# Macaron block on one core: x loaded first and half of it transposed on TensorE, statistics on VectorE, spare banks in attention's last cycle, output stores on two queues

## The chip, the cores and the metric

One core of a Trainium2 chip runs the whole program. The metric is the device time of one execution in microseconds (us), over several executions; the profile is of one more execution.

## The reference

x has 4 sequences of 512 tokens of width 128, all in 32-bit floats. The layer is feed-forward, attention, feed-forward, each on the layer-normalised rows and added back:

```python
x = x + 0.5 * ffn(layernorm(x))
x = x + attn(layernorm(x))
x = x + 0.5 * ffn(layernorm(x))

# ffn: top-1 of 8 experts
probs = softmax(xt @ w_router);  sel = argmax(probs);  wgt = max(probs)
y = relu(xt @ w1[sel] + b1[sel]) @ w2[sel] + b2[sel]       # 128 -> 512 -> 128
out = wgt * y

# attn: a linear recurrence along the sequence, 16 heads of 8
q = x @ Wq.T;  v = x @ Wv.T;  lam = sigmoid(beta)           # one lam per head
state[s] = lam * state[s-1] + v[s]
y = layernorm(q * state) * ln_gamma + ln_beta
out = (y * silu(x @ Wg.T)) @ Wo.T
```

## The kernel before

The 2048 tokens are 16 row tiles of 128, in four groups (one sequence each). X holds the rows in SBUF, token on the partition, with eight more columns for router logits. XT holds the transposed rows by group. Every engine has its program written out by hand, in order; engines meet only through semaphores.

**Head.** SyncE (SP) issues all loads on its queue: constants CST, the transposed x in two halves (XT), half-precision constants HALF, x in two halves (X), then the weights W1, W2 and B2. TensorE warms up on zeros (`keep_warm`), multiplies XT by the router (`route`, one call a group, into `logit_bank`), and `choose_first` on VectorE picks the expert of each token, two groups at a time. Layer-norm statistics are made group by group: `ln_stats` on VectorE for groups 0, 1 and 2, `last_stats` on ScalarE for group 3. `rsqrt_x` on GpSimd makes the reciprocal root, `normalise` on ScalarE writes XN, and `store_xn` sends it to memory. `routing` on VectorE turns the choice into a slot for each token, with `slot_table` on TensorE (rank matmuls, 28 keep-warm matmuls, 16 matmuls that sort token numbers by slot into `row_of_slot`, keep-warm again).

**Feed-forward.** There are 23 slot tiles (NJ) of 128 tokens with one expert each. GpSimd gathers each tile's normalised rows from memory (`gather`, which waits for `row_of_slot` and for all four stores of XN). TensorE transposes a tile (`turn`), multiplies by the first expert matrix (`up`, line 473) and the second (`down`, line 483); ScalarE makes the relu (`hidden`), VectorE copies the weights and adds the bias (`finish`, line 768). `store_y` on SP sends each tile to memory, `gather_back` on GpSimd fetches the rows of a row tile as soon as the slot tiles that can hold them are stored, and `combine` on VectorE adds them to X.

**Attention** runs in four cycles b, one a group. TensorE transposes XN (`open_`), ScalarE evacuates it to XT, TensorE projects v, q and the gate. VectorE scans v (`scan`, from bank psV), multiplies by q (`times_q`, from psQ); TensorE centres (`centre`, psD); ScalarE squares and VectorE applies the gate. `route_part` adds this input's part of the second routing's logits, `token_variance` sums the squares, `out_beta` and `out_gamma` multiply by the output matrix; the result lies in psB, psC and psS. psS (line 161) holds four things: the last row tile's two products, the router part and the variance. `add_beta` and `add_gamma` on VectorE add all into X; they count `x2_sb` and `s_free`. `row_sums` and `ln_aggr` make the statistics of the third layer norm for groups 0 to 2, `last_stats` on ScalarE those of group 3, after both counters are full.

**Tail.** The last feed-forward's `combine_out` finishes X tile by tile, and `store_out` on SP writes the output in four pieces.

Of the kernel before, what the change touches and what calls it, by code (L numbers as in the profile page):

```python
# [5 lines left out]
ALU = mybir.AluOpType  # L6
# [14 lines left out]
E = 8  # L21
# [28 lines left out]
def program(nc, x, xt, w1, b2, w2, attn, const, half, out):  # L50
    with ExitStack() as ctx:
# [110 lines left out]

        def turn_bank(b):
            return psT if b else psD

# [9 lines left out]
        x_in, xt_in = sems("x_in", 2), sems("xt_in", 2)  # L175
# [30 lines left out]
        vy_ps, vy_sb, ry_sb, o_ps = sem("vy_ps"), sem("vy_sb"), sem("ry_sb"), sem("o_ps")  # L206
# [5 lines left out]
        def _(sp):  # L212
            def load_xt(u):
                sp.dma_start(XT[:, 2 * u:2 * u + 2, :].rearrange("p g n -> p (g n)"),
                             xt[:, 2 * u * SEQ:(2 * u + 2) * SEQ]).then_inc(xt_in[u], 16)

            def load_x(u):
                c = slice(2 * u * TG, (2 * u + 2) * TG)
                sp.dma_start(X[:, c, 0:H], x_rows[:, c, :]).then_inc(x_in[u], 16)
# [16 lines left out]
            for u in range(2):  # L236
                load_xt(u)
            sp.dma_start(HALF[:, :], half).then_inc(half_in, 16)
            for u in range(2):
                load_x(u)  # L240
# [10 lines left out]
            for j in range(NJ):  # L251
                store_y(1, j)
                if j == 20:
                    store_out(0, 4)
            store_out(4, 8)
            store_out(8, NT - 1)
            store_out(NT - 1, NT)
            sp.wait_ge(out_st, 16 * NG)

        @block.gpsimd  # L260
        def _(pool):
            pows = [0]

            def rsqrt_x(n, g):
                pows[0] += 1
                c = slice(g * TG, (g + 1) * TG)
                if n != 1 and g == NG - 1:
                    pool.wait_ge(sum_sb, 4 * (n // 2) + 4)
                else:
                    pool.wait_ge(var_sb[n], g + 1)  # L270
# [31 lines left out]
            for g in (0, 1, 3, 2):  # L302
                rsqrt_x(0, g)
# [18 lines left out]
        def _(act):  # L322
            def store_xn(g):
                act.wait_ge(xn_sb[0], (1, 2, 4, 3)[g])
                act.dma_start(xn_rows[0][:, g * TG:(g + 1) * TG, :],
                              XN[:, g * TG:(g + 1) * TG, :]).then_inc(xn_out[0], 16)

# [4 lines left out]
            def last_stats(k):  # L332
# [6 lines left out]
                act.wait_ge(sum_sb, 4 * k + 1)  # L339
                nc.scalar.activation(nmean[:, c], sums[:, 0, :], ACT.Copy, scale=-1.0 / H).then_inc(sum_sb, 1)  # L340
                act.wait_ge(sum_sb, 4 * k + 2)
# [5 lines left out]
                act.wait_ge(sum_sb, 4 * k + 3)  # L347
# [7 lines left out]
            def normalise(n, g, part=range(TG)):  # L355
                act.wait_ge(rstd_sb[n], (1, 2, 4, 3)[g] if n == 0 else g + 1)
# [25 lines left out]
            act.wait_ge(cst_in, 16)  # L382
            act.wait_ge(x_in[1], 16)
            last_stats(0)
            for g in (0, 1, 3, 2):
# [30 lines left out]
            normalise(2, 2)  # L416
            act.wait_ge(x2_sb, NG)
            act.wait_ge(s_free, NG)
            last_stats(1)
            normalise(2, 3)  # L420
            softmax_exp(1)
            for j in range(NJ):
                hidden(1, j)

# [568 lines left out]
```

## Time and profile before

| | |
|---|---|
| median of 3 runs (lowest, highest) | 187.1 us (186.47, 188.44) |
| profiled execution | 188.69 us, of which the span from first to last instruction 186.8 |
| busy share of the span: TensorE, VectorE, ScalarE, GpSimd | 86%, 57%, 48%, 53% |
| mean granted clock of TensorE | 0.955 |
| first gather of the first and of the second feed-forward | 29.57 us, 124.99 us |
| attention, from its first projection to its last add | 80.2 to 113.7 us |

An engine's busy share is a mean over stages that different engines bound. The chain of work that ended last says which of them did in which stage.

### The profile page before, as it was taken

What the parts mean: (1) busy time and instruction counts of PE and PEld (TensorE: products, weight loads), DVE (VectorE), ACT (ScalarE), POOL (GpSimd) and SP (SyncE); (2) the same over time, 40 slices, a digit from 0 to 9 for tenths busy, and PEclk for the clock granted to TensorE, in tenths of its full rate; (3) what the DMA queues carried; (4) which work ended last, traced back from release to release, by engine and by line L of the source; (5) the groups of instructions that cost most, each with busy time, mean ns of one, the idle gap of its engine ahead of it and who ended that gap; (6) DMA issues with size and microseconds to landing.
All of it is one profiled execution on the core that took longest, in us unless ns stands there. A gap on an engine that the chain in (4) does not pass through costs nothing.

```text
span 186.8 us, 3984 instructions
## 1 busy us (share of the span) xinstructions
PE 161.1 (86%) x1144; PEld 133.1 (71%) x1144; DVE 107.0 (57%) x407; ACT 90.1 (48%) x287; POOL 98.2 (53%) x117
## 2 busy tenths in 40 slices
PE   7794991999999999989999997986999999999300
PEld 3781450799999999945877783444999999999200
DVE  1069961344655588696798887963344444554520
ACT  0039770266564655952633446631456656565100
POOL 5025205787777765775224242227787776766240
PEclk9999999699999999999999999998899999999955
DMA  5999991223249631221000021011233388432613
GB/s 152 303 330 352 387 298 29 58 79 87 80 76 67 128 84 46 84 61 28 0 0 4 30 82 59 0 60 45 68 84 88 84 69 66 127 84 70 183 53 90
DMA packets 17427, 19.03 MB, mean 102 GB/s; under 512 B 2336, under 2 KB 12576, under 8 KB 17408
## 3 DMA queue, kind: packets, MB, share of 16 engines
q1 hardware_dynamic: 14192, 12.29, 20.7%
q0 software_dynamic: 2496, 5.12, 16.3%
q10 hardware_dynamic: 720, 1.38, 2.3%
q8 instruction: 11, 0.18, 0.4%
q14 instruction: 8, 0.07, 0.1%
HBM read 12.62 MB, written 6.16 MB: 101 GB/s over the span
## 4 chain that ended last, share of the span: by engine, by line
PE 60%; DMA 15%; ACT 10%; DVE 5%; issue 3%; POOL 3%; SPq 1%; ACTq 1%; POOLq 0%; DVEq 0%
PE psH L473 23%; PE psY L483 20%; ACT XN L359 5%; DMA X<-x 5%; DMA xn_rows<-XN 3%; PE psT L465 3%; DMA xg<-xn_rows,row_of_slot 3%; DMA y_rows<-ys 2%; PE psH L549 2%; PE psY L544 2%; ACT sq L344 2%; PE psV L517 2%; PE psD L534 2%; PE psQ L517 1%; PE psV L429 1%
## 5 line engine op out<-in xcount | busy, mean ns | idle before, releaser
L368 ACT ACTIVATE hid<-psH,w1c 128x128 f32<-128x128 f32 x184 | 52.6, 369 | 46.9 <-PE psH L473 45.4
L286 POOL DMA_INDIRECT xg<-xn_rows,row_of_slot x46 | 44.9, 977 | 28.0 <-DMA xn_rows<-XN 14.6
L473 PE MATMUL psH<-xgt,w1c 128*128 128x128 f32 x368 | 50.9, 284 | 0.1
L473 PEld LDWEIGHTS psH<-xgt,w1c 128*128 128x128 f32 x368 | 46.8, 199 | 1.1 <-issue 1.0
L483 PE MATMUL psY<-W,hid 128*128 x352 | 46.7, 276 | 0.0
L483 PEld LDWEIGHTS psY<-W,hid 128*128 128x128 f32 x352 | 43.0, 192 | 0.1
L294 POOL DMA_INDIRECT yg<-y_rows,slot_row x32 | 31.3, 978 | 17.9 <-DMA y_rows<-ys 12.0
L763 DVE COPY w1c<-W 128x516 f32 x46 | 20.7, 449 | 18.6 <-PE psH L473 9.3
L768 DVE TENSOR_TENSOR ys<-psY,B 128x128 f32<-128x128 f32 x44 | 12.8, 291 | 24.3 <-PE psY L483 23.6
L359 ACT ACTIVATE XN<-X,nmr,rstd 128x128 f32<-128x128 f32 x48 | 19.8, 483 | 7.8 <-POOL nmr L273 6.4
L271 POOL TENSOR_TENSOR rstd<-vare,neg_half 128x4 f32<-128x4 f32 x12 | 12.3, 1022 | 21.4 <-DVE vare L663 15.2
L429 PE MATMUL psH<-idle 128*128 128x512 f16 x80 | 19.1, 397 | 0.0
L465 PE MATMUL psT<-CST,xg 128*128 128x128 f32 x46 | 13.2, 288 | 6.4 <-DMA xg<-xn_rows,row_of_slot 6.2
L753 DVE COPY xgt<-psT 128x128 f32<-128x128 f32 x46 | 12.9, 281 | 8.6 <-PE psT L465 8.6
L429 PEld LDWEIGHTS psH<-idle 128*128 128x128 f16 x80 | 8.1, 103 | 9.6 <-issue 1.6
L465 PEld LDWEIGHTS psT<-CST,xg 128*128 128x128 f32 x46 | 6.9, 151 | 8.5 <-issue 8.0
L793 DVE SCALAR_TENSOR_TENSOR X<-yg,half_w,X 128x128 f32<-128x128 f32 x32 | 10.3, 344 | 4.2 <-DMA yg<-y_rows,slot_row 4.2
L279 POOL TENSOR_TENSOR rstd_y<-vary,neg_half 128x4 f32<-128x4 f32 x4 | 4.1, 1023 | 13.1 <-DVE vary L834 13.1
L651 DVE BATCH_NORM_STATS2 bns<-X 128x6 f32<-128x128 f32 x28 | 6.0, 278 | 6.6 <-DMA X<-x 6.6
L336 ACT ACT_TABLE_LOAD x1 | 1.3, 1283 | 12.5 <-DMA X<-x 12.5
L376 ACT ACTIVATE gate<-psG 128x512 f32<-128x512 f32 x4 | 2.4, 597 | 8.8 <-PE psG L517 8.8
L429 PE MATMUL psT<-idle 128*128 128x512 f16 x12 | 5.6, 624 | 1.2 <-DVE idle L866 1.2
(132 smaller groups left out, 179.2 us busy)
## 6 DMA issues: line engine op xcount, KB each, us to landing
y_rows<-ys SPq DMA_DIRECT2D x46, 64.0 KB, 2.6
W<-w SPq DMA_DIRECT2D x1, 2064.0 KB, 13.9
W<-w SPq DMA_DIRECT2D x1, 2048.0 KB, 14.8
XT<-xt SPq DMA_DIRECT2D x2, 512.0 KB, 6.0
X<-x SPq DMA_DIRECT2D x2, 512.0 KB, 8.8
xn_rows<-XN ACTq DMA_DIRECT2D x4, 256.0 KB, 4.4
xn_rows<-XN SPq DMA_DIRECT2D x4, 256.0 KB, 2.4
xg<-xn_rows,row_of_slot POOLq DMA_INDIRECT x46, 2.7
```

Of the source, the lines that this page charges most:

```text
L271: nc.gpsimd.tensor_tensor(rstd[:, c], vare[:, c], neg_half[:, :], ALU.pow).then_inc(pow_sb, 1)
L286: pool.indirect_dma_start(out=xg[:, j, :], out_offset=None, in_=xn_dram[k], in_offset=bass.IndirectOffsetOnAxis(ap=row_of_slot[:, j:j + 1] ...
L294: pool.indirect_dma_start(out=yg[:, t, :], out_offset=None, in_=y_dram[k][0:READY[t] * P, :], in_offset=bass.IndirectOffsetOnAxis(ap=slot_ ...
L359: last = nc.scalar.activation(XN[:, t, :], X[:, t, 0:H], ACT.Identity, scale=rstd[:, t:t + 1], bias=nmr[:, t:t + 1])
L368: nc.scalar.activation(hid[:, u, c * P:(c + 1) * P], psH[u][:, c * P:(c + 1) * P], ACT.Relu, bias=w1c[:, j % RING, F + c:F + c + 1]).then_ ...
L429: nc.tensor.matmul(bank_[:, :], idle[:, 0:P], idle[:, :], start=True, stop=True)
L465: nc.tensor.transpose(psT[:, 0:P], xg[:, j, :], ident).then_inc(xg_ps[k], 1)
L473: last = nc.tensor.matmul(psH[j % 2][:, c * P:(c + 1) * P], w1c[:, j % RING, c * P:(c + 1) * P], xgt[:, j % HRING, :], start=True, stop=True)
L483: last = nc.tensor.matmul(y_bank(j)[:, 0:H], hid[:, j % 2, c * P:(c + 1) * P], W2[:, bass.ds(e, 1), c * H:(c + 1) * H].rearrange("p e n -> ...
L753: v.tensor_copy(xgt[:, j % HRING, :], psT[:, 0:P]).then_inc(xg_sb[k], 1)
L763: v.tensor_copy(w1c[:, j % RING, :], W1[:, e, :].rearrange("p e n -> p (e n)")).then_inc(w1_sb[k], 1)
L768: v.tensor_tensor(ys[:, j, :], y_bank(j)[:, 0:H], B2[:, e, :].rearrange("p e n -> p (e n)"), ALU.add).then_inc(y_sb[k], 1)
```

## The change

Six edits.

1. Loads: x comes right after the constants, in three pieces (group 0, group 1, groups 2 and 3), then the transposed x of groups 2 and 3 alone. TensorE transposes groups 0 and 1 from X into two banks (`turn_x` into `first_bank`), and ScalarE copies them to XT (`evacuate`), each with a semaphore.
2. ScalarE makes an empty activation at the start, and `last_stats(0)` is gone: VectorE makes the statistics of groups 0, 1 and 2 ahead of the first `choose_first`, and group 3's behind the routing's scan. The normalise order becomes 0, 1, 2, 3.
3. Keep-warm matmuls: 5, 2 and 6 at the head in place of 6, 2 and 4, and 14 in place of 12 after each `slot_table`.
4. The combines of row tiles 9 and 10 go behind the first scan and the first multiplication by q.
5. Attention: in the last cycle the router part goes to psV and the variance to psQ (`r_bank`, `var_bank`), the variance comes ahead of `out_beta` on TensorE and ahead of the row sums on VectorE. In all cycles `out_gamma` counts psC by itself (`c_ps`), and `add_gamma` adds the three tiles of psC first, then the last tile's two parts. Group 2's `ln_aggr` moves behind the second routing's scan; ScalarE makes `last_stats()` before it normalises group 2.
6. Output: six pieces instead of four, rows 0 to 7 from ScalarE's queue (the first after its relu of tile 21), the others from SP.

The diff, without declarations and renamed arguments:

```diff
+        def r_bank(b):
+            return psS if b < NG - 1 else psV
+
+        def var_bank(b):
+            return psS if b < NG - 1 else psQ
+
...
+        def first_bank(g):
+            return (psT, psH[0])[g]
+
...
         def _(sp):
-            def load_xt(u):
-                sp.dma_start(XT[:, 2 * u:2 * u + 2, :].rearrange("p g n -> p (g n)"),
-                             xt[:, 2 * u * SEQ:(2 * u + 2) * SEQ]).then_inc(xt_in[u], 16)
-
-            def load_x(u):
-                c = slice(2 * u * TG, (2 * u + 2) * TG)
-                sp.dma_start(X[:, c, 0:H], x_rows[:, c, :]).then_inc(x_in[u], 16)
+            def load_x(g0, g1, sem_):
+                c = slice(g0 * TG, g1 * TG)
+                sp.dma_start(X[:, c, 0:H], x_rows[:, c, :]).then_inc(sem_, 16)
...
-            for u in range(2):
-                load_xt(u)
+            load_x(0, 1, x_in[0])
+            load_x(1, 2, x_in[1])
+            load_x(2, NG, x_in[2])
+            sp.dma_start(XT[:, 2:NG, :].rearrange("p g n -> p (g n)"), xt).then_inc(xt_in, 16)
             sp.dma_start(HALF[:, :], half).then_inc(half_in, 16)
-            for u in range(2):
-                load_x(u)
             sp.dma_start(W1[:, :, :], w1.rearrange("e p n -> p e n")).then_inc(w1_in, 16)
...
                 store_y(1, j)
-                if j == 20:
-                    store_out(0, 4)
-            store_out(4, 8)
-            store_out(8, NT - 1)
+            store_out(8, 12)
+            store_out(12, 14)
+            store_out(14, NT - 1)
             store_out(NT - 1, NT)
-            sp.wait_ge(out_st, 16 * NG)
+            sp.wait_ge(out_st, 16 * 6)
...
             pool.wait_ge(nh_set, 1)
-            for g in (0, 1, 3, 2):
+            for g in range(NG):
                 rsqrt_x(0, g)
...
             def store_xn(g):
-                act.wait_ge(xn_sb[0], (1, 2, 4, 3)[g])
+                act.wait_ge(xn_sb[0], g + 1)
                 act.dma_start(xn_rows[0][:, g * TG:(g + 1) * TG, :],
...
+
+            def store_out(t0, t1):
+                act.wait_ge(add_sb, t1)
+                act.dma_start(out_rows[:, t0:t1, :], X[:, t0:t1, 0:H]).then_inc(out_st, 16)
...
-            def last_stats(k):
+            def last_stats():
...
-            act.wait_ge(cst_in, 16)
-            act.wait_ge(x_in[1], 16)
-            last_stats(0)
-            for g in (0, 1, 3, 2):
+            act.wait_ge(idle_sb, 1)
+            nc.scalar.activation(act_probe[:, :], idle[:, 0:1], ACT.Identity)
+            for g in range(2):
+                evacuate(0, g, first_bank(g))
+            for g in range(NG):
                 normalise(0, g)
...
             normalise(2, 1)
-            normalise(2, 2)
             act.wait_ge(x2_sb, NG)
             act.wait_ge(s_free, NG)
-            last_stats(1)
+            last_stats()
+            normalise(2, 2)
             normalise(2, 3)
...
                 hidden(1, j)
+                if j == 21:
+                    store_out(0, 4)
+            store_out(4, 8)
...
             def route(g):
-                pe.wait_ge(xt_in[g // 2], 16)
+                if g < 2:
+                    pe.wait_ge(xt_sb[0], g + 1)
+                else:
+                    pe.wait_ge(xt_in, 16)
                 for i in range(TG):
...
                 last.then_inc(row_ps[k], 1)
-                keep_warm(12, psH[0])
+                keep_warm(14, psH[0])
...
-                if b:
+                if b == NG - 1:
+                    pe.wait_ge(scan_sb, NG)
+                elif b:
                     pe.wait_ge(s_free, b)
...
                 for i in range(TG):
-                    last = nc.tensor.matmul(psS[:, S_R + i * E:S_R + (i + 1) * E], XT[:, b, i * P:(i + 1) * P],
+                    last = nc.tensor.matmul(r_bank(b)[:, S_R + i * E:S_R + (i + 1) * E], XT[:, b, i * P:(i + 1) * P],
                                             router[:, :], start=True, stop=True)
...
                 pe.wait_ge(sq_sb, b + 1)
-                pe.wait_ge(r_sb, b + 1)
+                if b < NG - 1:
+                    pe.wait_ge(r_sb, b + 1)
+                else:
+                    pe.wait_ge(yq_sb, NG)
                 for i in range(TG):
-                    last = nc.tensor.matmul(psS[:, S_VAR + i:S_VAR + i + 1], sq[:, b % 2, i * P:(i + 1) * P],
+                    last = nc.tensor.matmul(var_bank(b)[:, S_VAR + i:S_VAR + i + 1], sq[:, b % 2, i * P:(i + 1) * P],
                                             CST[:, C_ONE:C_ONE + 1], start=True, stop=True)
...
                 for i in range(TG - 1):
-                    out_part(psC, i * HX, wo_gamma, dg, b, i)
+                    last = out_part(psC, i * HX, wo_gamma, dg, b, i)
+                last.then_inc(c_ps, 1)
+                if b == NG - 1:
+                    pe.wait_ge(s_free, b)
                 pe.wait_ge(vy_sb, b + 1)
...
             pe.wait_ge(idle_sb, 1)
-            keep_warm(6, psT)
+            keep_warm(5, psV)
             pe.wait_ge(cst_in, 16)
...
                              start=True, stop=True).then_inc(rw_ps, 1)
-            keep_warm(2, psT)
+            keep_warm(2, psV)
+            for g in range(2):
+                pe.wait_ge(x_in[g], 16)
+                turn_x(X, g, first_bank(g), xt_ps[0])
             pe.wait_ge(rw_sb, 1)
...
                 route(g)
-            keep_warm(4, psT)
+            keep_warm(6, psV)
             pe.wait_ge(half_in, 16)
...
                     project_g(b + 1)
-                out_beta(b)
-                token_variance(b)
+                if b + 1 < NG:
+                    out_beta(b)
+                    token_variance(b)
+                else:
+                    token_variance(b)
+                    out_beta(b)
                 out_gamma(b)
...
                 if k == 0:
-                    dve.wait_ge(x_in[1], 16)
-                    ln_stats(0, 2)
+                    ln_stats(0, NG - 1)
+                else:
+                    ln_aggr(2, NG - 2)
                 dve.wait_ge(rank_ps[k], 1)
...
                 dve.wait_ge(std_sb, b + 1)
-                v.tensor_tensor(X[:, c, H:HX], psS[:, S_R:S_R + TG * E].rearrange("p (t e) -> p t e", e=E),
+                v.tensor_tensor(X[:, c, H:HX], r_bank(b)[:, S_R:S_R + TG * E].rearrange("p (t e) -> p t e", e=E),
                                 over(std[:, c], E), ALU.mult).then_inc(r_sb, 1)
...
                 dve.wait_ge(vy_ps, b + 1)
-                v.tensor_scalar(vary[:, b % 2, :], psS[:, S_VAR:S_VAR + TG], 1.0 / H, EPS, ALU.mult,
+                v.tensor_scalar(vary[:, b % 2, :], var_bank(b)[:, S_VAR:S_VAR + TG], 1.0 / H, EPS, ALU.mult,
                                 ALU.add).then_inc(vy_sb, 1)
...
                 dve.wait_ge(beta_sb, b + 1)
+                dve.wait_ge(ry_sb, b + 1)
+                dve.wait_ge(c_ps, b + 1)
+                for i in range(TG - 1):
+                    last = add(i, psC[:, i * HX:(i + 1) * HX])
+                last.then_inc(x2_sb, 1)
                 dve.wait_ge(o_ps, b + 1)
-                dve.wait_ge(ry_sb, b + 1)
-                last_tile = mark(v.tensor_tensor(X[:, t, :], X[:, t, :], psS[:, S_BETA:S_BETA + HX], ALU.add))
-                add(0, psC[:, 0:HX])
-                dve.wait_ge(order, last_tile)
+                step(v.tensor_tensor(X[:, t, :], X[:, t, :], psS[:, S_BETA:S_BETA + HX], ALU.add))
                 add(TG - 1, psS[:, S_GAMMA:S_GAMMA + HX]).then_inc(s_free, 1)
-                add(1, psC[:, HX:2 * HX])
-                add(2, psC[:, 2 * HX:3 * HX]).then_inc(x2_sb, 1)
...
             ln_stats(0, 0)
+            dve.wait_ge(x_in[1], 16)
+            ln_stats(0, 1)
+            dve.wait_ge(x_in[2], 16)
+            ln_stats(0, 2)
             dve.wait_ge(cst_in, 16)
             choose_first(0)
-            ln_stats(0, 1)
             chosen = choose_first(1)
...
                     combine_stats(8)
-                    combine_stats(9)
-            combine_stats(10)
             scan(0)
             times_q(0)
-            combine_stats(11)
+            for t in range(9, 12):
+                combine_stats(t)
             for b in range(NG):
...
                     times_q(b + 1)
+                if b == NG - 1:
+                    var_y(b)
                 if b:
...
                     choose_second(0, 2)
-                var_y(b)
+                if b < NG - 1:
+                    var_y(b)
                 add_beta(b)
-                if b:
+                if 0 < b < NG - 1:
                     dve.wait_ge(order, summed)
...
             chosen = choose_second(2, NG)
+            dve.wait_ge(order, summed)
             routing(1, chosen)
```

## Rows read from the trace of the kernel before

**Rows 1.** The chain that ended last, at the head: start us, us, what.
```profile
3.09 9.35 DMA X<-x
...
12.51 1.28 ACT L336
...
17.33 1.55 ACT XN L359 x4
...
25.07 3.65 DMA xn_rows<-XN
...
29.57 2.75 DMA xg<-xn_rows,row_of_slot
```

**Rows 2.** The timeline at the head: start us, us, engine, line, operation, tiles.
```profile
1.18 2.74 PE L429 MATMUL psT<-idle 128*128 128x512 f16 x6 [1.18 <-DVE idle L866]
...
6.07 3.55 PE L440 MATMUL psD<-router,XT 128*128 128x8 f32 x16 [1.06 <-DMA XT<-xt]
...
10.91 0.87 DVE L651 BATCH_NORM_STATS2 bns<-X 128x6 f32<-128x128 f32 x4 [6.57 <-DMA X<-x]
...
12.63 1.05 POOL L271 TENSOR_TENSOR rstd<-vare,neg_half 128x4 f32<-128x4 f32 x1 [9.69 <-DVE vare L663]
...
15.01 0.22 DVE L669 TENSOR_REDUCE rmax<-psQ 128x8 f32<-128x64 f32 x1
...
18.39 0.28 DVE L699 TENSOR_SCALAR full<-psV 128x128 f32<-128x128 f32 x1
...
25.73 0.18 DVE L740 CAST row_of_slot<-psG 128x23 int32<-128x23 f32 x1 [0.36 <-PE psG L456]
```

**Rows 3.** Part 6 of the page: DMA issues, KB each, median us to landing.
```profile
xn_rows<-XN ACTq DMA_DIRECT2D x4, 256.0 KB, 4.4
```

**Rows 4.** Busy time in three stretches; the third-last column is TensorE's granted clock.
```profile
115.00:116.00 1.00, 0.32 (x3) 0.23 (x4) 0.59 (x2) 1.00 (x8) 0.00 (x0) 1.00 0.00 0
...
129.00:129.25 0.25, 0.25 (x5) 0.25 (x4) 0.19 (x1) 0.00 (x0) 0.25 (x1) 0.86 0.00 0
...
132.50:132.75 0.25, 0.25 (x4) 0.25 (x4) 0.00 (x0) 0.00 (x0) 0.01 (x1) 0.81 0.00 0
```

**Rows 5.** The timeline at the second feed-forward's first transpose.
```profile
127.64 0.14 PEld L465 LDWEIGHTS psT<-CST,xg 128*128 128x128 f32 x1 [2.55 <-issue]
```

**Rows 6.** The timeline where attention starts.
```profile
80.20 1.02 PE L517 MATMUL psV<-XT,AW 128*128 128x512 f32 x2
...
81.75 1.20 DVE L809 TENSOR_TENSOR_SCAN state<-decay_row,psV 128x512 f32<-128x512 f32 x1
```

**Rows 7.** The timeline of attention's last cycle.
```profile
108.22 1.06 PE L544 MATMUL psY<-router,XT 128*128 128x8 f32 x8 [0.46 <-DVE X L847]
...
110.90 0.16 DVE L834 TENSOR_SCALAR vary<-psY 128x4 f32<-128x4 f32 x1 [0.61 <-PE psY L567]
...
112.29 0.30 DVE L854 TENSOR_TENSOR X<-X,psY 128x136 f32<-128x136 f32 x1 [0.17 <-POOL rstd_y L279]
...
113.04 0.62 DVE L847 SCALAR_TENSOR_TENSOR X<-psH,rstd_y,X 128x136 f32<-128x136 f32 x2
...
115.07 0.29 ACT L336 ACTIVATE sq<-X 128x128 f32<-128x128 f32 x1
```

**Rows 8.** The chain that ended last, the last store of normalised rows.
```profile
121.66 2.58 DMA xn_rows<-XN
```

**Rows 9.** The chain that ended last, at the tail.
```profile
173.83 3.81 DMA y_rows<-ys
...
179.15 2.47 DMA yg<-y_rows,slot_row
```

**Rows 10.** Line 228, the store of y tile 20, issued at 172.0.
```profile
DMA to landing us min/median/max: 1.5/1.5/1.5
```

**Rows 11.** Line 294, the gather issued at 173.8.
```profile
DMA to landing us min/median/max: 4.0/4.0/4.0
```

**Rows 12.** The timeline of ScalarE before the last expert tile.
```profile
172.51 1.15 ACT L368 ACTIVATE hid<-psH,w1c 128x128 f32<-128x128 f32 x4 [0.64 <-PE psH L473]
```

More of the change, by code:

```diff
@@ L173, in program @@
         psRank, psRow = psV, psG
-        x_in, xt_in = sems("x_in", 2), sems("xt_in", 2)
+        x_in, xt_in = sems("x_in", 3), sem("xt_in")
         w1_in, b2_in = sem("w1_in"), sem("b2_in")
@@ L205, in program @@
         r_ps, r_sb, beta_ps, beta_sb = sem("r_ps"), sem("r_sb"), sem("beta_ps"), sem("beta_sb")
-        vy_ps, vy_sb, ry_sb, o_ps = sem("vy_ps"), sem("vy_sb"), sem("ry_sb"), sem("o_ps")
+        vy_ps, vy_sb, ry_sb, c_ps, o_ps = sem("vy_ps"), sem("vy_sb"), sem("ry_sb"), sem("c_ps"), sem("o_ps")
         s_free, x2_sb = sem("s_free"), sem("x2_sb")
@@ L266, in rsqrt_x @@
                 c = slice(g * TG, (g + 1) * TG)
-                if n != 1 and g == NG - 1:
-                    pool.wait_ge(sum_sb, 4 * (n // 2) + 4)
+                if n == 2 and g == NG - 1:
+                    pool.wait_ge(sum_sb, 4)
                 else:
@@ L338, in last_stats @@
                 last.then_inc(sum_sb, 1)
-                act.wait_ge(sum_sb, 4 * k + 1)
+                act.wait_ge(sum_sb, 1)
                 nc.scalar.activation(nmean[:, c], sums[:, 0, :], ACT.Copy, scale=-1.0 / H).then_inc(sum_sb, 1)
-                act.wait_ge(sum_sb, 4 * k + 2)
+                act.wait_ge(sum_sb, 2)
                 for i in range(TG):
@@ L346, in last_stats @@
                 last.then_inc(sum_sb, 1)
-                act.wait_ge(sum_sb, 4 * k + 3)
+                act.wait_ge(sum_sb, 3)
                 nc.scalar.activation(vare[:, c], sums[:, 1, :], ACT.Identity, scale=1.0 / H,
@@ L355, in normalise @@
             def normalise(n, g, part=range(TG)):
-                act.wait_ge(rstd_sb[n], (1, 2, 4, 3)[g] if n == 0 else g + 1)
+                act.wait_ge(rstd_sb[n], g + 1)
                 for i in part:
@@ L977 @@
         "x": np.ascontiguousarray(a["L0_attn_x"].reshape(NT, P, H).transpose(1, 0, 2).reshape(T, H)),
-        "xt": np.ascontiguousarray(a["L0_attn_x"].reshape(T, H).T),
+        "xt": np.ascontiguousarray(a["L0_attn_x"].reshape(T, H)[2 * SEQ:].T),
         "w1": np.ascontiguousarray(np.concatenate([w1, b1], axis=2)),
```

## Prediction

> **What bounds the kernel now.** I read the share table first: TensorE is busy 86% of the span, but this is an average over five stages, so the second view is the chain of work that ended last, cut by stage. In the two feed-forward stages the chain alternates the two groups of expert matmuls, tile after tile, and nothing in the diff touches them. Everything else in the chain is what can move, in four places.
>
> At the head the chain never touches TensorE [rows 1]: the second half of x lands at 3.09 + 9.35 = 12.44 us, behind all of the transposed x; ScalarE then loads its table (1.28), makes the last group's statistics (to 17.33) and normalises four groups one after another; the last store of normalised rows leaves at 25.07, lands at 28.72, and the gathers start at 29.57. Beside that runs the routing on VectorE, whose row table is written at 25.73 [rows 2]: it is 2.8 us early, so the stores are what ends the head.
>
> In attention the chain goes through TensorE until its last cycle, where TensorE waits 0.46 us for VectorE before the router matmuls [rows 7]. After attention ScalarE is the chain: statistics from 115.07, normalise, store issued at 121.66, landed 124.24 [rows 7, 8].
>
> At the tail the chain leaves TensorE: the store of y tile 21 takes 3.81 us, the last gather is issued at 179.15 and takes 2.47 [rows 9], then one add and one store.
>
> The fourth place is TensorE's clock, which shows in the granted-clock column: in the first matmuls of the second feed-forward it is at the lower level (1.2 GHz) from about 129.2 to 132.6 us [rows 4], after TensorE had sat idle for 2.55 us until 127.64 [rows 5]. At the first feed-forward it falls in the same way after a longer idle time.
>
> **The head, part by part.** The loads change order. The first half of the transposed x was in by 6.07 (the wait in front of that row is for it), and the first half of x by 10.91 [rows 2]; between them 512 + 134 + 512 KB, so 239 KB/us. In the new order x takes the place that the transposed x had: groups 0 and 1 land at about 4.9 and 6.0, groups 2 and 3 at 6.0 + 512/239 = 8.1, the remaining transposed half at 10.3. Bound from above: x lands no earlier than it did (10.9 and 12.4). I take the first, since bytes ahead in the queue are what differs.
>
> Eight transposes are added, behind which 16 router matmuls wait. TensorE is slow here although the clock column says nothing of it: 16 router matmul passes take 3.55 us, 0.22 each [rows 2], where eight take 1.06, 0.13 each, in attention [rows 7]. No row shows a transpose at that pace; the nearest are this 0.22 for a short pass and 2.74/6 = 0.46 for a 512-column pass [rows 2]. I take 0.27 each, nearer to the short one: 1.1 us a group, so turns end at 6.1 and 7.2. Each group's copy by ScalarE costs below the 1.55 of four normalising instructions [rows 1] and is hidden by the next group's turn. Routes are four times 1.78 us, so the logits of the last group come at 7.2 + 7.1 = 14.3 us. The second choosing of experts started at 15.01 [rows 2], because VectorE was late, so the routing gains at most 0.7. I take 0.5, and the row table is written near 25.2. Its wait of 0.36 us for the row matmuls stays: two keep-warm matmuls are added in front of them, but the 28 that follow need fewer at the low clock.
>
> The ScalarE statistics (12.51 to 17.33 less the table load, 3.5 us) vanish from the head; the table load goes to the first 3 us, under the loads. VectorE gets one more group of statistics. Since groups 0 to 2 are in by 8.1 and the logits come later, three groups are made while VectorE would wait (it was idle 6.57 us before 10.91). The last one stays in the slot behind the routing's scan, between 15.01 and 18.39, which already held a group: cost nothing there, and with the routing's 0.5 it is done at 17.9. From a group's statistics to its normalising GpSimd needs 1.5 us (1.05 of it the power in rows 2), so ScalarE starts group 3 at 19.4, having finished the other three by about 13.5, and issues the last store at 21.1. This store takes 4.4 us, the median of the four [rows 3], not the 3.65 of the last one [rows 1], since the weights are still loading beside it. It lands at 25.5, and with the 0.85 from landing to gather (28.72 to 29.57) the gathers start at 26.35. **Head: 29.57 - 26.35 = 3.2 us**, bounds 2.5 and 3.7. Row table and stores are now late together; neither has slack.
>
> **Attention.** The first scan needs the projection that ends at 80.20 + 1.02 = 81.22 but starts at 81.75 [rows 6] behind two combines that the change puts after it. **0.5 us.** The combines now delay group 2's statistics by about 1 us; who waits is GpSimd (one reciprocal root, then its last gather) and ScalarE's normalising of group 2, both needed later.
>
> In the last cycle the router matmuls write a bank that the last scan has freed and no longer wait for the adds: 0.46 us [rows 7]. The variance goes ahead of three output matmuls, worth some 0.8. So the variance, before 110.90, comes at 109.65. From there the adds began 1.39 later (112.29) and ended at 113.66 [rows 7]. VectorE still has row sums and the beta add to do, so I count 1.65 to the adds, 1.5 for the five of them (one step now waits for its predecessor, 0.1), and get 112.85: 0.8 earlier. ScalarE takes up the statistics at once: at 115.07 it was behind the normalising of group 2, which now comes after. 112.85 + 3.5 (the same statistics as at the head) = 116.4; group 2's root is ready at 116.9, since its aggregation has moved behind the second scan. Two groups of 1.65 bring the last store to 120.25, against 121.66, so **1.4 us**, of which 0.8 is the cycle and 0.6 the order. The route table, with the moved aggregation in front of it, gains 0.7 and stays just ahead. In the other cycles adds and beta part swap places: s_free comes about 0.55 later, before the router matmuls need it.
>
> **Clock.** Both stretches at the low level last about 3.4 us (129.2 to 132.6 by the two edge rows [rows 4]). If TensorE alone set the pace, half speed would cost 1.7; with copies and relus in between I take 1.1, bounds 0 and 1.7. Two more keep-warm matmuls and earlier gathers shrink the idle time in front from 2.55 to about 1.1 us in the second and to about the same in the first. A pause around 115 us, 0.68 of it in one microsecond [rows 4], left the clock at 2.4 GHz; the shrunken pauses are nearer to that one than to 2.55. **2.2 us** for both, bounds 0 and 3.4.
>
> **Tail.** The store of rows 0 to 3 leaves SyncE, where it sat ahead of y tile 21. Tile 20's store landed in 1.5 us [rows 10], tile 21's in 3.81, an excess of 2.3, of which all could go. The last gather follows the one before by 1.26, so its start moves as tile 21's landing does. ScalarE issues the store in the 0.64 us before its last tile [rows 12]; a longer issue would stall the last expert tile one for one. Against the full 2.3: a gather on the third queue, at the same moment, took 4.0 us [rows 11]. A queue of its own had not saved it, so part of the excess is in the engines that all queues share; and the last two gathers now overlap with two stores that used to wait. I take **1.0 us**, bounds -0.5 and 2.3.
>
> The Trainium skill, DMA: Bandwidth & Descriptors, section Issuing engines are not separate DMA queues, speaks against this part: transfers started by different engines run on the same sixteen DMA engines and interleave. By that rule alone the tail would give about nothing. The 4.0 us gather agrees with it, the 1.5 of tile 20 just before does not settle it.
>
> **Sum.** 3.2 + 0.5 + 1.4 + 2.2 + 1.0 = 8.3. The profiled execution took 188.69 us (span 186.8 and 1.9 around it), 1.6 above the median of 187.1. Against its own time the kernel comes to 180.4; if the excess is in none of the repaired stalls, the median comes to 178.8. A stalled execution has more to repair, so I stay between: **179.6**.
>
> **Rivals.** *The clock falls again* at one or both starts: the pause shrinks but doesn't vanish. For it: it fell both times; against: the pause is less than half. 179.6 + 1.1 or 2.2 = 180.7 to 181.8. *The tail gives nothing*, being shared engines and not a shared queue: 180.6; with more contention for the last gathers 182.1. For it the 4.0, against it that only stores behind the large one were slow on that queue. *The head's new relay is too slow, and the kernel slower*: DMA, TensorE at low clock, ScalarE, TensorE, VectorE now stand in series before the logits. The row table comes 10.9 us after they do (15.01 to 25.91). Logits at 18.3 would eat the head's gain, at 23.4 the other 5.1 too; this needs (23.4 - 14.3)/8 = 1.1 us more for each transpose, 1.4 instead of 0.27. At 25 us it would be 188.7. Nothing in the rows is that slow.
>
> **How the numbers follow.** All as forecast 0.50; clock falls again 0.24; tail gives nothing 0.14; routing or x later, so that the head gives half (181.2) 0.09; relay makes it slower 0.03. One per cent, 1.9 us, is about what runs that spread from 186.5 to 188.4 can tell. Low end: 187.1 less 3.7, 1.9, 2.2 and 2.3 is 177.0. High end: 187.1 less 2.5 and 1.4 is 183.2, clock and tail both lost; I give 183.0. Nearly all cases are faster by over 1%: 0.94, within 0.04, slower 0.02.
>
> **What the profile after would show.** Transposes before 8 us and routes ending near 14.3; first gather near 26.3 with the row table less than 1 us before it; last scan's bank read without a wait in TensorE; statistics on ScalarE starting within 0.3 us of the last add; granted clock at 1.00 through both feed-forward starts; tile 21's store landing under 3 us. The prediction is wrong if the gather still starts after 28, if the clock falls, or if the last gathers take 4 us each.

## The result and the profile after

The changed kernel takes 180.81 us (median of 4 executions, 180.45 to 181.05); the kernel before, in 4 executions beside it, 187.01 (186.47 to 188.44). The ratio is 0.9655, with a 95% interval of 0.9611 to 0.9698: 6.2 us less. The profiled execution took 181.04 us, its span 179.1. The profiled one of before took 188.69, 1.7 above its median here, so the traces give 7.65 us of difference to explain where the medians give 6.2.

I laid both traces side by side at ten points. A step gains what its difference grows by:

| point of the run (start, us) | before | after | difference | this step |
|---|---|---|---|---|
| first gather | 29.57 | 25.74 | -3.83 | -3.83 |
| first second-matrix matmul | 37.38 | 32.20 | -5.18 | -1.35 |
| attention's first projection | 80.20 | 76.70 | -3.50 | **+1.68** |
| first scan | 81.75 | 77.76 | -3.99 | -0.49 |
| end of attention's last add | 113.66 | 108.80 | -4.86 | -0.87 |
| first gather, second feed-forward | 124.99 | 119.37 | -5.62 | -0.76 |
| first transpose there | 127.67 | 122.05 | -5.62 | 0 |
| first second-matrix matmul there | 132.61 | 125.63 | -6.98 | -1.36 |
| last bias add (tile 22) | 174.60 | 167.87 | -6.73 | +0.25 |
| end of the span | 186.8 | 179.1 | -7.7 | -0.97 |

The third step is the surprise: 1.68 us of what head and clock had gained is lost inside a feed-forward that the diff doesn't touch.

**Head.** The chain of the kernel after (start, length, what), which answers to [rows 1, 2]:

```profile
1.16 4.09 DMA X<-x
...
5.30 1.12 PE psT L445 x4
6.42 1.02 PE psH L445 x4
7.43 3.30 PE psD L455 x16
10.74 3.41 PE psQ L455 x16
14.15 2.57 PE psV L441 x6
...
17.14 7.09 PE psH L441 x28
24.23 0.77 PE psG L471 x16
...
25.03 0.20 DVE row_of_slot L771
```

Before, this chain ran through the loads, ScalarE and the stores and never touched TensorE. Now it goes x, transposes (1.12 a group), routes, keep-warm matmuls, row matmuls. The profile puts the end of the head down to the route table, in the timeline of the first gather and of TensorE behind it (the bracket is the idle time and what ended it):

```profile
25.74 1.16 POOL L290 DMA_INDIRECT xg<-xn_rows,row_of_slot  x1 [6.71 <-DVE row_of_slot L771]
28.61 0.30 PE L480 MATMUL psT<-CST,xg 128*128 128x128 f32 x1 [0.59 <-DMA xg<-xn_rows,row_of_slot]
32.20 1.15 PE L498 MATMUL psY<-W,hid 128*128 x8
```

The distances say that the last store of normalised rows ended it all the same, by some 0.2 us. It landed at 24.84 (issued at 20.74, 4.1 to landing), 0.90 before the gather. Where a bracket names the stores, as in one of the runs below (interleave), the gather follows the landing by 0.83 to 0.88:

```profile
25.59 1.16 POOL L293 DMA_INDIRECT xg<-xn_rows,row_of_slot  x1 [7.33 <-DMA xn_rows<-XN]
```

Where the table alone ends the head, the gather follows it by 0.30 (stats_early: 24.48 to 24.78); here it is 0.53.

The wait ahead of the first transpose is 0.59 us, and from it to the first second-matrix matmul it takes 3.59 us instead of 4.93.

**First feed-forward.** The chain around the first combine:

```profile
54.54 0.95 POOL xg L290
55.49 0.30 issue
55.80 4.80 DMA yg<-y_rows,slot_row
60.59 0.03 issue
60.62 0.36 DVE X L824
...
61.64 0.30 PE psT L480
```

and what VectorE and TensorE lose there, in the timeline:

```profile
60.62 0.35 DVE L824 SCALAR_TENSOR_TENSOR X<-yg,half_w,X 128x128 f32<-128x128 f32 x1 [2.01 <-DMA yg<-y_rows,slot_row]
61.64 0.30 PE L480 MATMUL psT<-CST,xg 128*128 128x128 f32 x1 [1.57 <-DVE xgt L784]
```

VectorE stands 2.01 us in front of the first combine; behind it in its program is the copy of the next transposed tile (`xgt`), for which TensorE stands 1.57. The rows that the combine wants were asked for at 55.80, because GpSimd's program first issues the 23 gathers of the inputs (25.74 to 55.49, 1.3 us each). This could be read before the change. Timeline of the kernel before, then its DMA issues in that microsecond (the last number is us to landing):

```profile
58.97 1.12 POOL L294 DMA_INDIRECT yg<-y_rows,slot_row  x1 [0.31 <-issue]
...
63.97 0.35 DVE L793 SCALAR_TENSOR_TENSOR X<-yg,half_w,X 128x128 f32<-128x128 f32 x1
```

```profile
yg<-y_rows,slot_row POOLq DMA_INDIRECT x1, 5.0
```

58.97 + 5.0 = 63.97: to the tenth of a microsecond, the data came when VectorE was free for them. There was no slack and, because both were just in time, no wait in any view.

**Attention and second start.** The last cycle, the order behind it and the second start in the timeline, to set against [rows 4 to 7]:

```profile
103.64 0.95 PE L561 MATMUL psV<-router,XT 128*128 128x8 f32 x8
...
105.58 0.16 DVE L865 TENSOR_SCALAR vary<-psQ 128x4 f32<-128x4 f32 x1
...
108.44 0.36 DVE L878 SCALAR_TENSOR_TENSOR X<-psY,rstd_y,X 128x136 f32<-128x136 f32 x1
...
108.89 0.31 ACT L344 ACTIVATE sq<-X 128x128 f32<-128x128 f32 x1 [2.72 <-DVE X L878]
...
122.05 0.30 PE L480 MATMUL psT<-CST,xg 128*128 128x128 f32 x1 [0.76 <-DMA xg<-xn_rows,row_of_slot]
...
125.63 1.06 PE L498 MATMUL psY<-W,hid 128*128 x8
```

No bracket on the router matmuls; ScalarE takes up the statistics 0.1 us after the last add; TensorE waits 0.76 us, and the granted clock stays at 1.00 (2.4 GHz).

**Tail.** The chain, which answers to [rows 9]:

```profile
166.86 2.09 DMA y_rows<-ys
...
169.21 1.08 POOL yg L298
170.29 0.99 issue
...
171.51 2.84 DMA yg<-y_rows,slot_row
...
174.37 0.35 DVE X L824
```

Tile 21's store takes 2.09 instead of 3.81.

### The profile page after: what moved, and what is told of

Read it like the earlier page. It is cut to its first block, busy times and chain, and to the rows that moved or that the text cites. A ratio compares the mean times of both kernels' runs of the same rounds, so it can differ in the third digit from the quotient of the medians.

```text
span 179.1 us, 4008 instructions
## 1 busy us (share of the span) xinstructions
PE 161.3 (90%) x1157; PEld 132.6 (74%) x1157; DVE 108.8 (61%) x417; ACT 88.2 (49%) x272; POOL 98.5 (55%) x117
## 4 chain that ended last, share of the span: by engine, by line
PE 60%; POOL 13%; DMA 10%; issue 7%; DVE 4%; ACT 2%; SPq 0%; POOLq 0%; DVEq 0%
PE psH L488 15%; PE psY L498 14%; POOL xg L290 12%; DMA yg<-y_rows,slot_row 4%; PE psH L441 4%; PE psH L566 3%; DMA X<-x 2%; PE psT L480 2%; PE psV L532 2%; PE psD L549 2%; PE psV L441 2%; PE psQ L455 2%; PE psD L455 2%; ACT XN L367 2%; PE psQ L532 2%
## 5 line engine op out<-in xcount | busy, mean ns | idle before, releaser
L290 POOL DMA_INDIRECT xg<-xn_rows,row_of_slot x46 | 45.5, 989 | 25.2 <-issue 13.1
L488 PE MATMUL psH<-xgt,w1c 128*128 128x128 f32 x368 | 49.0, 276 | 0.1
L488 PEld LDWEIGHTS psH<-xgt,w1c 128*128 128x128 f32 x368 | 44.7, 192 | 1.0 <-issue 1.0
L794 DVE COPY w1c<-W 128x516 f32 x46 | 20.0, 435 | 18.3 <-PE psH L488 9.3
L441 PE MATMUL psH<-idle 128*128 128x512 f16 x84 | 19.9, 395 | 0.0
L441 PE MATMUL psV<-idle 128*128 128x512 f16 x21 | 8.4, 531 | 1.2 <-DVE idle L897 1.2
L681 DVE BATCH_NORM_STATS2 bns<-X 128x6 f32<-128x128 f32 x32 | 6.9, 278 | 1.2 <-DMA X<-x 1.2
L338 ACT COPY XT<-psT 128x512 f32<-128x512 f32 x4 | 2.3, 586 | 7.6 <-PE psT L445 7.6
```

The costliest lines, as they stand in the source:

```text
L290: pool.indirect_dma_start(out=xg[:, j, :], out_offset=None, in_=xn_dram[k], in_offset=bass.IndirectOffsetOnAxis(ap=row_of_slot[:, j:j + 1] ...
L441: nc.tensor.matmul(bank_[:, :], idle[:, 0:P], idle[:, :], start=True, stop=True)
L488: last = nc.tensor.matmul(psH[j % 2][:, c * P:(c + 1) * P], w1c[:, j % RING, c * P:(c + 1) * P], xgt[:, j % HRING, :], start=True, stop=True)
L794: v.tensor_copy(w1c[:, j % RING, :], W1[:, e, :].rearrange("p e n -> p (e n)")).then_inc(w1_sb[k], 1)
```

## Experiments

Each was timed in 6 executions beside the kernel before, whose median in the three batches was 186.81, 187.43 and 186.99 us; so where times of two batches are compared, a difference under some 0.6 us says nothing by itself. "After" is the changed kernel; diffs are against it, its marks are those of the table.

**Where the 1.68 us went: interleave**

```diff
-                for j in range(NJ):
+                gather_tiles(k, 0, NJ if k else 20)
...
             gather(0)
-            gather_back(0, 0, 9)
+            for t in range(3):
+                gather_back(0, t, t + 1)
+                gather_tiles(0, 20 + t, 21 + t)
+            gather_back(0, 3, 9)
```

> GpSimd issues the first three gathers of results (row tiles 0 to 2) between the last gathers of inputs of the first feed-forward, instead of behind all 23. Theory A (the head's gain is partly lost because VectorE, in order, waits at tile 13 for the first result, which GpSimd issues only after 23 gathers): the wait of 2.0 us before the first combine goes, TensorE's pause of 1.6 us goes, and the kernel is 1.5 to 1.9 us faster than the changed kernel, near 179.1. Rival B (the result lands late because the DMA engines are busy then, 4.8 us after issue): the landing stretches instead, and the time stays within 0.4 us of the changed kernel.

178.95 us (178.69 to 179.8), ratio 0.9612 [0.9565, 0.9659]; no execution overlaps with those of after. In the timeline the first result is fetched at 51.90 and the combine has no bracket:

```profile
51.90 0.94 POOL L301 DMA_INDIRECT yg<-y_rows,slot_row  x1 [0.30 <-issue]
53.15 0.94 POOL L293 DMA_INDIRECT xg<-xn_rows,row_of_slot  x1 [0.30 <-issue]
...
58.38 0.34 DVE L830 SCALAR_TENSOR_TENSOR X<-yg,half_w,X 128x128 f32<-128x128 f32 x1
```

The scan starts at 75.83 instead of 77.76. From the first second-matrix matmul to that scan it takes 43.78 us, against 45.56 in after. The order of GpSimd's queue is the cause.

**What the first clock gain is worth: cold1 and interleave_cold1**

```diff
-                keep_warm(14, psH[0])
+                keep_warm(4 if k == 0 else 14, psH[0])
```

> The changed kernel with 4 keep-warm matmuls instead of 14 behind the first slot table, so that TensorE idles some 3.2 us before the first expert tile. Both theories expect the granted clock to fall to 0.5 in the first feed-forward and its first tile to end about 1.2 us later. Theory A: the later start only shortens VectorE's wait at tile 13, so the time stays within 0.4 us of the changed kernel. Rival B: 1.2 us slower, near 182.0.

181.2 us (180.46 to 181.89), not to be told from after. Timeline of cold1, then its windows (length; busy time of TensorE, its weight loads, VectorE, ScalarE, GpSimd; granted clock; DMA share; GB/s):

```profile
29.36 0.34 PE L480 MATMUL psT<-CST,xg 128*128 128x128 f32 x1 [3.31 <-DMA xg<-xn_rows,row_of_slot]
...
34.06 1.15 PE L498 MATMUL psY<-W,hid 128*128 x8
...
60.66 0.35 DVE L824 SCALAR_TENSOR_TENSOR X<-yg,half_w,X 128x128 f32<-128x128 f32 x1 [0.19 <-DMA yg<-y_rows,slot_row]
```

```profile
30.00:31.00 1.00, 1.00 (x6) 0.86 (x5) 0.45 (x2) 0.00 (x0) 0.69 (x2) 0.50 0.22 57
31.00:32.00 1.00, 1.00 (x6) 1.00 (x6) 0.00 (x0) 0.00 (x0) 0.70 (x2) 0.50 0.03 8
```

The clock fell to 0.50 (1.2 GHz), the first second-matrix matmul came 1.86 us later than in after, and the first combine 0.04 later: only VectorE's wait shrank, from 2.01 to 0.19. Of the 1.86, 1.11 is the clock (4.70 us from the first transpose, not 3.59); 0.75 is a later head in this execution, which didn't delay the combine because the 23 gathers took 29.34 us instead of 30.06. The same edit on interleave:

> Both edits together. Theory A: with the wait at tile 13 gone there is nothing left to absorb the low clock, so this is 1.0 to 1.4 us slower than the interleaved kernel, near 180.3. Rival B: the same 1.2 us above the changed kernel as with the 4 keep-warm matmuls alone.

180.81 us (180.18 to 181.53), 1.9 above interleave, more than expected. From first transpose to second-matrix matmul it took 4.94 against 3.60, so 1.34 is the clock; the rest is a head that was 0.93 late in this execution (first transpose 29.38 against 28.45) from causes ahead of the edit: its route table was written at 25.85, against 24.30. With GpSimd's queue in order, the first clock gain counts in full; behind it, it counts nothing that the times can tell (cold1 is 0.4 above after).

**The second clock gain: cold2** (`keep_warm(4 if k == 1 else 14, psH[0])`)

> The changed kernel with 4 keep-warm matmuls instead of 14 behind the second slot table. In the second feed-forward the first combine stands three tiles later and has about 3 us of slack, so both theories expect the granted clock to fall at its start and the kernel to be 1.1 to 1.4 us slower, near 182.1. If it is less, the prediction's price for the second low stretch was too high.

182.03 us (181.58 to 182.98), 1.2 above after. In the timeline the two matmuls are 4.75 apart, not 3.58; in the windows, with the columns as above, the clock between them:

```profile
122.82 0.30 PE L480 MATMUL psT<-CST,xg 128*128 128x128 f32 x1 [2.94 <-DMA xg<-xn_rows,row_of_slot]
...
127.57 1.06 PE L498 MATMUL psY<-W,hid 128*128 x8
```

```profile
124.00:125.00 1.00, 1.00 (x6) 1.00 (x6) 0.40 (x1) 0.00 (x0) 0.88 (x1) 0.50 0.26 66
```

**The tail: tail_sp4**

```diff
                 store_y(1, j)
-            store_out(8, 12)
-            store_out(12, 14)
-            store_out(14, NT - 1)
+                if j == 20:
+                    store_out(0, 4)
+            store_out(4, 8)
+            store_out(8, NT - 1)
             store_out(NT - 1, NT)
...
                 hidden(1, j)
-                if j == 21:
-                    store_out(0, 4)
-            store_out(4, 8)
```

> The changed kernel with the output stores as before: four pieces, all from SyncE. Theory (the queue): the store of y tile 21 stands behind 256 KB again and lands in 3.5 to 4 us instead of 2.1, the last gather starts about 1.2 us later and the kernel is 0.6 to 1.2 us slower than the changed one. Rival (the sixteen shared DMA engines, whichever queue feeds them): tile 21's store stays near 2 us and the time within 0.3 us.

180.74 us (180.06 to 181.23): no difference from after. SyncE's timeline and the chain of this kernel:

```profile
161.05 4.11 SPq L233 DMA_DIRECT2D y_rows<-ys  x3
165.21 0.43 SPq L237 DMA_DIRECT2D out<-X  x1
```

```profile
164.84 3.54 DMA y_rows<-ys
...
168.65 0.94 POOL yg L299
```

The tile store that is slow here, tile 20's, left at 164.84, ahead of the large output store on the same queue (165.21), and yet took 3.54 us; tile 21's, behind it, took 2.8. Standing behind the large store can't explain the 3.54; sharing with it what moves the bytes could, which no run here tests by itself. From the last bias add to the last gather it takes 3.51 us here, 3.64 in after and 2.7 to 3.95 in the other eleven kernels, all with the new stores. So neither the times nor the rows put the 4.55 of before down to the old order.

**Attention's last cycle: cycle_old and cycle_adds_old.** The first puts banks and order of the last cycle back and keeps the new order of adds; the second puts the adds back as well (the last three lines).

```diff
         def r_bank(b):
-            return psS if b < NG - 1 else psV
+            return psS
...
         def var_bank(b):
-            return psS if b < NG - 1 else psQ
+            return psS
...
-                if b + 1 < NG:
-                    out_beta(b)
-                    token_variance(b)
-                else:
-                    token_variance(b)
-                    out_beta(b)
+                out_beta(b)
+                token_variance(b)
...
                 add(TG - 1, psS[:, S_GAMMA:S_GAMMA + HX]).then_inc(s_free, 1)
+                add(1, psC[:, HX:2 * HX])
+                add(2, psC[:, 2 * HX:3 * HX]).then_inc(x2_sb, 1)
```

> The changed kernel with the last cycle's router part and variance back in the shared bank and the variance behind the three output matmuls, for TensorE and VectorE; the order of the adds, the moved aggregation and the order of ScalarE's normalising stay as changed. Theory: 0.7 to 1.0 us later at the last add of attention and at the second feed-forward's first gather, and as much slower in all. Rival (the order alone gave the 1.65 us): the first gather of the second feed-forward moves by less than 0.3.

> As the kernel with the last cycle's old banks and variance order, and in addition the old order of the adds in all cycles (the last row tile's first, which frees the shared bank early). With the old banks alone attention's last cycle cost 1.7 us, twice the prediction's 0.8. Theory: half of that is the new order of the adds, which frees the shared bank 0.6 us later and hurts only while the router part waits for it; with both old the cost falls to 0.8 to 1.1 us against the changed kernel. Rival: the adds don't matter, the cost stays 1.5 to 1.8 us.

cycle_old: 183.55 us (183.09 to 184.84); from first projection to last add 33.80 us against 32.10 in after. cycle_adds_old: 181.98 (181.15 to 183.62), and 33.17. Their router matmuls in the timeline, the first row of cycle_old:

```profile
105.61 1.06 PE L559 MATMUL psY<-router,XT 128*128 128x8 f32 x8 [1.08 <-DVE X L867]
```

```profile
104.60 1.06 PE L559 MATMUL psY<-router,XT 128*128 128x8 f32 x8 [0.46 <-DVE X L866]
```

The second bracket is the 0.46 of before [rows 7]. With the new adds on the shared bank it grows to 1.08. So the two edits belong together: the new order frees psS 0.6 us later, and only the spare banks keep that from being felt. The first of the two also started attention 0.76 late, which is in its 183.55.

**Combines: combine_old**

```diff
                     combine_stats(8)
+                    combine_stats(9)
+            combine_stats(10)
             scan(0)
             times_q(0)
-            for t in range(9, 12):
-                combine_stats(t)
+            combine_stats(11)
```

> The changed kernel with the combines of row tiles 9 and 10 ahead of the first scan again. Theory: the scan starts 0.5 us later after its projection and everything behind it shifts by 0.5, so 0.4 to 0.6 us slower. Rival: the wait for the projection was the limit either way, no change within 0.2.

181.75 us (180.11 to 182.59), 0.9 above after, but spread over 2.5 us. First projection to first scan 1.55 us, as before; after has 1.06. At attention's last add 0.45 of it remains.

**Order behind attention: order_old**

```diff
             normalise(2, 1)
+            normalise(2, 2)
             act.wait_ge(x2_sb, NG)
...
             last_stats()
-            normalise(2, 2)
...
-                if 0 < b < NG - 1:
+                if b:
                     dve.wait_ge(order, summed)
```

> The changed kernel with ScalarE's normalising of group 2 ahead of its last statistics again, and group 2's aggregation in the last cycle instead of behind the routing's scan. Theory (the prediction's term): from the last add of attention to the first gather of the second feed-forward 0.5 to 0.8 us more than the changed kernel's 10.6, and as much slower in all. Rival (the moves cancel: the aggregation returns to a slot where VectorE waited anyway): within 0.2 us.

182.63 us (181.48 to 183.64), 1.8 above after, more than expected. Last add to second gather takes 11.43 us against 10.57, and 0.16 is lost in the cycle: that is the order. The rest is a second price, in the timeline of the second start:

```profile
123.32 0.30 PE L480 MATMUL psT<-CST,xg 128*128 128x128 f32 x1 [1.70 <-DMA xg<-xn_rows,row_of_slot]
...
128.25 1.06 PE L498 MATMUL psY<-W,hid 128*128 x8
```

TensorE now waits 1.70 us, and the distance is 4.93 instead of 3.58: the clock has fallen. In this execution 0.86 us of ScalarE's order cost 1.35 more in the clock. Perhaps not in all six: three took 181.48 to 182.43 us at mean granted clocks of 0.980 to 0.982, the other three, the profiled one among them, 182.83 to 183.64 at 0.937 to 0.966. Where the clock fell in those without a trace isn't shown.

**The head: act_stats, stats_early, head_short,** all on top of interleave. act_stats lets ScalarE make group 3's statistics again, behind its two copies:

```diff
                 evacuate(0, g, first_bank(g))
+            act.wait_ge(cst_in, 16)
+            act.wait_ge(x_in[2], 16)
+            last_stats(0)
             for g in range(NG):
```

stats_early lets VectorE make them between the two choosings:

```diff
             choose_first(0)
+            ln_stats(0, NG - 1)
             chosen = choose_first(1)
```

with 4 keep-warm matmuls instead of 6 behind the routes; head_short has besides:

```diff
-                keep_warm(28, psH[0])
+                keep_warm(28 if k else 24, psH[0])
```

> The interleaved kernel, but group 3's statistics at the head on ScalarE again, behind its two copies and ahead of its normalising, as soon as x is in. Theory A (x first is what shortened the head; who makes the last statistics matters little): ScalarE starts them near 8.3, ends near 11.8 and issues the last store of normalised rows near 20.2, and the first gather stays within 0.5 us of the interleaved kernel's 25.6; the time is the same within 0.5. Theory B (taking the statistics off ScalarE is what shortened it): the four normalises end 3.5 us later and the first gather starts 2 to 3.5 us later, the kernel is 2 us slower or more.

> The interleaved kernel with two more edits at the head: VectorE makes group 3's statistics between the two choosings of experts, where it waited 1.9 us for the logits, and 4 keep-warm matmuls instead of 6 stand in front of the slot table. Theory: what ended the head of the changed kernel is the route table on VectorE, with 1.4 us of statistics in it, and the stores of normalised rows stand just behind; with both earlier the first gather starts 0.7 to 1.0 us earlier than in the changed kernel (25.7), and the kernel is 0.5 to 1.0 us faster than the interleaved one. Rival: the route table waits for TensorE's row matmuls behind the 28 keep-warm matmuls, which end no earlier; then the first gather moves by less than 0.3 us and the time stays within 0.3 us of the interleaved kernel.

> The kernel with early statistics, and 24 instead of 28 keep-warm matmuls between the rank matmuls and the row matmuls of the first slot table. In the kernel with early statistics VectorE waited 0.90 us for the row matmuls, which stood behind the 28. Theory: the route table comes 0.6 to 0.8 us earlier, near 23.6, the first gather near 24.1, and the kernel is 0.5 to 0.8 us faster than with 28. Rival: the last store of normalised rows (issued at 16.9) lands after 23.6 or the first weights come late, and the first gather moves by less than 0.2.

act_stats: 179.2 us (178.39 to 180.18), the first gather at 26.04 against 25.59 in interleave. Its last store left at 19.82, no later than interleave's 19.96, so who makes the statistics matters little. ScalarE begins them at 8.54 instead of 13.80: x is in at least 4.0 us earlier, and the 1.28 us of its table load lie ahead of x. So the gain lies in the new loads and the early table load; no run puts either back, so how they share it is not shown. stats_early: 178.65 (177.84 to 180.22), too near to interleave to tell, gather at 24.78. The route table is then alone at the end of the head, with a wait for the row matmuls; in head_short that wait is gone (timelines, stats_early first):

```profile
24.30 0.18 DVE L775 CAST row_of_slot<-psG 128x23 int32<-128x23 f32 x1 [0.90 <-PE psG L477]
```

```profile
24.72 0.18 DVE L775 CAST row_of_slot<-psG 128x23 int32<-128x23 f32 x1
```

head_short takes 178.42 us (177.92 to 179.35), ratio 0.954 [0.9488, 0.9592]. From the second choosing to the table it needs 9.93 us against 10.69, but in its profiled execution the logits were 1.2 late, so its table came no earlier; the times don't tell it from stats_early. Both beat both kernels: head_short is 2.4 us under after and 8.6 under before.

## Why the prediction was right, step by step

The time (179.6 forecast, 180.81 measured) lies within the range. Five of the seven terms hold in place and, within 0.7 us, in size; the first clock term and the tail do not reach the end.

- **Head, 3.2: 3.83.** Transposes at 1.12 a group (taken: 1.1), logits at 14.19 (14.3), route table at 25.03 (25.2). The path was right too: the last store, then 0.9 to the gather (taken: 0.85). The mis-sized term is this store: I let it land at 25.5, but it left 0.36 earlier (20.74) and took 4.1 instead of 4.4, to 24.84. act_stats shows that taking the statistics off ScalarE was not needed for it.
- **Scan, 0.5: 0.49,** undone by combine_old.
- **Last cycle 0.8 and order 0.6: 0.87 and 0.76.** Undone, the cycle costs 1.70 with the new adds kept and 1.07 without them, the order 1.0 and through the clock more.
- **Clock, 1.1 each: 1.35 and 1.36.** The level held at both starts, behind waits of 0.59 and 0.76; interleave_cold1 prices the first at 1.34 us, cold2 the second at 1.17. The 2.55 in the prediction is the idle time of the weight loads [rows 5]; the matmul's own wait there was 2.08. Which of the two edits held the level isn't shown, since no run has 12 keep-warm matmuls. Two of them are 0.46 us (14 take 3.20), so without them the waits would be about 1.05 and 1.22, an estimate; combine_old held 1.00 behind 1.45. So the earlier gathers may have been enough.
- **The failed step: "2.2 us for both".** The first 1.1 was counted through to the end. It is given back, with 0.3 of the head, in front of the first combine. I wrote that nothing in the diff touches the feed-forward and took a stage that isn't touched for one that shifts as a whole. But it has a second path, GpSimd's 23 gathers and the 5 us of the first result, which moves with the first gather and gets nothing of the clock: its data came 3.35 us earlier, not 5.18 (3.83, less 0.66 that the 23 gathers took longer, and a landing 0.2 shorter). cold1 (taking the clock gain away costs nothing that the times can tell) and interleave (1.9 us come back) show it from both sides.
- **Tail, 1.0: nothing.** The rival that I gave 14% is what happened: tail_sp4 has the old stores and the same time. The traces differ by 0.97 there, but that is one execution of before, and the time from the last bias add to the last gather varies by over 1 us between kernels with equal stores. The rule of the Trainium skill, DMA: Bandwidth & Descriptors, section Issuing engines are not separate DMA queues, that transfers started by different engines run on the same sixteen DMA engines, would give about nothing for this edit, and so it was; the 3.54 us of a store ahead of the large one does not contradict it. Why before's own execution took 4.55 from the last bias add to the last gather stays open.

The local gains add up to 8.7 us (3.83, 1.35, 0.49, 0.87, 0.76, 1.36); less 1.68 and 0.25 given back it is 6.7, the trace's 7.7 without the tail. Against medians 6.2 remain. Forecast was 8.3 less 0.8, for a profiled execution above its median: the tail's 1.0 and the lost first clock gain were too much, the larger head and clock too little. That these errors partly cancel is luck.

## What to carry to other kernels

A gain at the start of a stage reaches its end only if every path through the stage starts earlier by as much: look for the first place where another engine's queue meets the main one (here the first combine), and compute when its data land, since a wait of zero in the trace may be a landing just in time. An order that costs under a microsecond in front of a stage that TensorE waits for can cost its clock as well. Before crediting a store with its queue, look whether one that left ahead of the large transfer was slow too.

## What the runs showed of the hardware that was not expected

In some executions the clock falls at the head although TensorE is hardly idle: in interleave it had waited 0.56 us before the first transposes and 0.63 before the next, and then stays at the lower level with no idle time at all. Windows of interleave (columns as above, two microseconds each):

```profile
8.00:10.00 2.00, 1.88 (x10) 1.78 (x11) 1.80 (x15) 1.55 (x4) 1.54 (x4) 0.56 1.02 387
10.00:12.00 2.00, 2.00 (x11) 2.00 (x11) 1.24 (x6) 1.57 (x5) 1.21 (x2) 0.50 1.04 402
```

There TensorE does the router matmuls, 8 columns each. The second sixteen of them in the timeline of interleave, at 0.50, and in that of after, under a column that says 1.00:

```profile
9.78 3.58 PE L461 MATMUL psQ<-router,XT 128*128 128x8 f32 x16
```

```profile
10.59 3.56 PE L455 MATMUL psQ<-router,XT 128*128 128x8 f32 x16
```

The pace is the same, 0.22 us each. The four transposes took 0.66 us in interleave, before the clock fell, and 1.12 in after. So in after the head seems to run at the lower level throughout the routes, and the column doesn't seem to show the level in which a run begins. That would also explain why the prediction found TensorE slow under a column of 1.00.

Nor does the length of a pause alone say whether the clock falls: order_old kept 2.4 GHz at its first start behind a wait of 1.69 us and lost it at its second behind 1.70; before lost it behind 2.08 and 4.16.
